# Compressed interaction network on one core: diagonal operand by DMA, sums split around the gathers

**Trace summary.** How to read it: one execution, slowest core, us unless ns; L and a number is a source line. 1 busy time by engine, 2 the same in 40 slices (tenths; PEclk the granted TensorE clock), 3 DMA queues, 4 the chain that set the end, 5 groups by cost and what they waited for, 6 DMA issues and landing times.

```text
span 810.3 us, 10086 instructions
## 1 busy us (share of the span) xinstructions
PE 694.2 (86%) x2894; PEld 514.0 (63%) x2894; DVE 492.8 (61%) x1258; ACT 465.5 (57%) x1607; POOL 525.6 (65%) x505
## 2 busy tenths in 40 slices
PE   0988978979989897878979989797887998879988
PEld 0765656656767665556658766565555875657867
DVE  2467874748644586774745567486674466748860
ACT  3365765665825755665662666655564376647961
POOL 3786684876844678484864558768484475855660
PEclk9999998998999998998999999999998999989998
DMA  6454303022030210304022040130304004030000
GB/s 183 119 159 162 108 4 114 4 55 63 20 100 2 71 47 16 101 3 115 4 62 56 3 114 3 43 75 3 115 3 116 3 3 114 4 115 2 0 1 1
DMA packets 35735, 46.32 MB, mean 57 GB/s; under 512 B 7328, under 2 KB 19983, under 8 KB 35552
## 3 DMA queue, kind: packets, MB, share of 16 engines
q1 hardware_dynamic: 29439, 41.75, 17.8%
q0 software_dynamic: 5664, 1.38, 2.0%
q10 hardware_dynamic: 576, 2.56, 0.9%
HBM read 40.41 MB, written 5.24 MB: 56 GB/s over the span
## 4 chain that ended last, share of the span: by engine, by line
POOL 37%; PE 23%; DMA 18%; issue 12%; DVE 6%; SPq 2%; ACT 1%; DVEq 0%; POOLq 0%
POOL eg L297 16%; POOL prod L315 6%; POOL prod L318 5%; DMA z<-x_by_field 5%; DMA x_by_field<-eg 5%; PE aux L615 5%; DMA eg<-tables,idx 5%; POOL prod L320 4%; PE ring L561 4%; PE ring L563 4%; PE ring L562 4%; POOL cur L322 4%; PE cur_ps L600 4%; DVE prod L486 3%; DVE prod L496 2%
## 5 line engine op out<-in xcount | busy, mean ns | idle before, releaser
L348 ACT ACTIVATE prod<-ring,xr 128x128 f32<-128x128 f32 x1472 | 415.2, 375 | 176.7 <-PE ring L563 169.6
L486 DVE SCALAR_TENSOR_TENSOR prod<-ring,xr,prod 128x128 f32<-128x128 f32 x1024 | 283.8, 342 | 172.3 <-PE ring L563 113.8
L561 PE MATMUL ring<-w1hi,chi 128*128 128x512 f32 (+1 forms) x640 | 317.4, 496 | 1.3 <-DVE clo L472 0.9
L563 PE MATMUL ring<-w1hi,clo 128*128 128x512 f32 (+1 forms) x640 | 256.1, 400 | 0.0
L562 PE MATMUL ring<-w1lo,chi 128*128 128x512 f32 (+1 forms) x640 | 255.8, 400 | 0.0
L297 POOL DMA_INDIRECT eg<-tables,idx x177 | 201.0, 1136 | 49.5 <-issue 49.2
L315 POOL TENSOR_TENSOR prod<-prod 128x512 f32<-128x512 f32 x64 | 90.8, 1418 | 188.2 <-DVE prod L496 188.2
L561 PEld LDWEIGHTS ring<-w1hi,chi 128*128 128x128 f32 x640 | 126.4, 197 | 56.5 <-issue 16.5
L562 PEld LDWEIGHTS ring<-w1lo,chi 128*128 128x128 f32 x640 | 126.0, 197 | 51.4 <-issue 25.0
L563 PEld LDWEIGHTS ring<-w1hi,clo 128*128 128x128 f32 x640 | 124.8, 195 | 27.9
L465 DVE TENSOR_TENSOR z<-z,a 120x1024 f32<-120x1024 f32 (+1 forms) x60 | 71.8, 1197 | 93.1 <-DMA z<-x_by_field 93.1
(11 more groups left out here) (60 smaller groups left out, 249.6 us busy)
## 6 DMA issues: line engine op xcount, KB each, us to landing
z<-x_by_field SPq DMA_DIRECT2D x105, 240.0 KB, 5.4
a<-x_by_field SPq DMA_DIRECT2D x15, 240.0 KB
x_by_field<-eg SPq DMA_DIRECT2D x30, 110.0 KB
eg<-tables,idx POOLq DMA_INDIRECT x177, 2.4
w_sb<-w SPq DMA_DIRECT2D x1, 2496.0 KB, 13.1
s_sb<-w ACTq DMA_DIRECT2D x3, 640.0 KB, 5.3
z<-x_by_field SPq DMA_DIRECT2D x14, 120.0 KB, 2.8
x_by_field<-eg SPq DMA_DIRECT2D x15, 100.0 KB
```

What stands on the lines that cost most here:

```text
L348: ins = nc.scalar.activation(prod[:, t % 2, FQ * k + i, :], bank(t, q)[:, i * H:(i + 1) * H], ACT.Copy, scale=xr[:, g % 2, n, f:f + 1])
L486: ins = nc.vector.scalar_tensor_tensor(out=v, in0=bank(t, q)[:, i * H:(i + 1) * H], scalar=xr[:, g % 2, n, f:f + 1], in1=v, op0=ALU.mult, ...
L561: nc.tensor.matmul(o, chi[:, g % 2, c], w1hi[:, w], start=True, stop=False)
L563: nc.tensor.matmul(o, clo[:, g % 2, c], w1hi[:, w], start=False, stop=True).then_inc(t_ready, 1)
```

**Starting point.**

| what | value |
|---|---|
| time, median of 3 runs | 806.7 us (806.14 to 815.25) |
| profiled execution: time, span | 812.23 us, 810.3 us |
| TensorE busy; mean granted clock | 694.2 us (86%); 0.949 |
| VectorE / ScalarE / GpSimd busy | 492.8 / 465.5 / 525.6 us |
| chain that ended last | GpSimd 37%, TensorE 23%, DMA 18%, issue 12% |
| gather, L297 (GpSimd) | x177, 1136 ns each |
| xbd, L308 (GpSimd) | x64, 754 ns |
| sums L315, L318, L320, L322 (GpSimd) | x64 each, 1418, 1286, 953, 675 ns |
| halves L496, L498 (VectorE) | x64 each, 1312, 647 ns |
| products, L486 (VectorE); L348 (ScalarE) | x1024, 342 ns; x1472, 375 ns |

**Task.**

```python
e = stack([tbl_f[ids[:, f]] for f in range(39)], axis=1)      # (512, 39, 16)
x0 = xk = e
for W in (f0, f1, f2):            # (39*39,128), (128*39,128), (128*39,128)
    z = einsum('bfd,bgd->bfgd', x0, xk).reshape(b, f * g, d)
    cur = einsum('bpd,pm->bmd', z, W)
    outs.append(cur); xk = cur
z = sum(concatenate(outs, axis=1), axis=-1)                   # (512, 384)
h = concatenate([z, dense_ctx], axis=1)                       # (512, 400)
h = maximum(h @ W_top1 + b_top1, 0)
h = maximum(h @ W_top2 + b_top2, 0)
y = h @ W_top3
```

**Modification.** xbd is no longer multiplied out of a mask on GpSimd: it is zeroed once, and eight DMAs a group write x into its diagonal blocks, sample by sample. GpSimd's first two sums of a tile run while the tile's products are made; then come the gathers (3, 3, 3, 2 a tile in place of 4, 4, 3, 0) and, after VectorE has joined the rest in three additions, the last two sums. The places of layer 0 that were used for the first group only now hold for all groups. Group 0's first half is loaded from two queues, and the first indices have an array of their own.

```diff
-Z_AFTER = (1, 3, 5, 7)
-L0_AT = (11, 14, 17, 20, 23, 26, 29)
-CHI_AFTER = 18
-CLO_AFTER = 12
-SUM_AFTER = 14
-R_AT, R_OUT_AFTER = 10, 6
+Z_AFTER = (9, 10, 11, 12)
+R_AT, R_OUT_AFTER = 20, 13
+L0_AT = (25, 27, 28, 30, 31, 33, 34)
+CHI_AFTER, CLO_AFTER, SUM_AFTER = 21, 14, 15
-H2_AT, H2_AFTER = 22, 13
-Y_AT, Y_AFTER = 26, 15
+H2_AT, H2_AFTER = 24, 14
+Y_AT, Y_AFTER = 28, 17
-GATHERS = (range(0, 4), range(4, 8), range(8, SLOTS), ())
+GATHERS = (range(0, 3), range(3, 6), range(6, 9), range(9, SLOTS))
-WARM = 24
+WARM = 20
...
+            def samples_apart(g):
+                u = g % 2
+                sp.wait_ge(aux_out, AUX["R" if g else "R half", g] + 1)
+                if g >= 2:
+                    sp.wait_ge(aux_mm, AUX["S", (g - 1) * GT - 1] + 1)
+                for b in range(TB):
+                    rows = slice(b * D, (b + 1) * D)
+                    sp.dma_start(xbd[rows, u, :, b, :], xr[rows, u, :, :]).then_inc(xbd_in[u], 16)
...
+            def early_sums(t):
+                v = prod[:, t % 2, :, :]
+                pool.wait_ge(dve_done, t * len(DVE_Q) + 2)
+                nc.gpsimd.tensor_tensor(v[:, 0:4, :], v[:, 0:4, :], v[:, 4:8, :], ALU.add).then_inc(pool_step, 1)
+                pool.wait_ge(pool_step, t * 3 + 1)
+                pool.wait_ge(dve_done, t * len(DVE_Q) + 3)
+                nc.gpsimd.tensor_tensor(v[:, 0:4, :], v[:, 0:4, :], v[:, 8:12, :], ALU.add).then_inc(pool_step, 1)
+
+            def last_sums(t):
+                v = prod[:, t % 2, :, :]
+                pool.wait_ge(joined, t + 1)
+                nc.gpsimd.tensor_tensor(v[:, 0:2, :], v[:, 0:2, :], v[:, 2:4, :], ALU.add).then_inc(pool_step, 1)
+                pool.wait_ge(pool_step, t * 3 + 3)
                 if t >= 2:
                     pool.wait_ge(aux_mm, AUX["S", t - 2] + 1)
...
+                nc.gpsimd.tensor_tensor(cur1[:, t % 2, :], v[:, 0, :], v[:, 1, :], ALU.add).then_inc(cur1_done, 1)
...
             for t in range(NT):
-                tile(t)
+                early_sums(t)
                 if t // GT + 2 < NG:
                     gather(t // GT + 2, GATHERS[t % GT])
+                last_sums(t)
...
-            def halve(t):
+            def join(t):
...
+                nc.vector.tensor_tensor(v[:, 12:16, :], v[:, 12:16, :], v[:, 16:20, :], ALU.add).then_inc(dve_step, 1)
+                dve.wait_ge(dve_step, t * 2 + 1)
                 dve.wait_ge(act_done, (t + 1) * len(ACT_Q))
+                nc.vector.tensor_tensor(v[:, 12:12 + n, :], v[:, 12:12 + n, :], v[:, 20:20 + n, :], ALU.add).then_inc(dve_step, 1)
+                dve.wait_ge(dve_step, t * 2 + 2)
+                dve.wait_ge(pool_step, t * 3 + 2)
+                nc.vector.tensor_tensor(v[:, 0:4, :], v[:, 0:4, :], v[:, 12:16, :], ALU.add).then_inc(joined, 1)
...
             def contract_d(t):
                 pe.wait_ge(aux_out, AUX["S", t])
                 pe.wait_ge(cur1_done, t + 1)
-                pe.wait_ge(xbd_done, t + 1)
+                g, n = divmod(t, GT)
+                pe.wait_ge(xbd_in[g % 2], (g // 2 + 1) * TB * 16)
```

More of the change, by code:

```diff
@@ L43 @@
 NSLOT = sum(min(FQ, NF - FQ * q) for q in ACT_Q)
-HALF = (NSLOT + 1) // 2
 HID1, HID2 = 512, 256
 ND = 16
-C_MASK, C_ID = 0, TB
-NC_CONST = C_ID + P
 PAIRS = [(0, 1), (1, 3), (3, 5), (5, 7)]
-Z_AFTER = (1, 3, 5, 7)
-L0_AT = (11, 14, 17, 20, 23, 26, 29)
-CHI_AFTER = 18
-CLO_AFTER = 12
-SUM_AFTER = 14
-R_AT, R_OUT_AFTER = 10, 6
+Z_AFTER = (9, 10, 11, 12)
+R_AT, R_OUT_AFTER = 20, 13
+L0_AT = (25, 27, 28, 30, 31, 33, 34)
+CHI_AFTER, CLO_AFTER, SUM_AFTER = 21, 14, 15
+HALF_Z_AFTER = (0, 1, 2, 3)
+HALF_R_AT, HALF_R_OUT_AFTER = 8, 5
+HALF_L0_AT = (7, 8, 9, 10, 11, 12, 13)
+HALF_CHI_AFTER, HALF_CLO_AFTER = 9, 6
 L2_AT, Z2_AFTER = 13, 7
 H1_AT, H1_AFTER = 16, 9
-H2_AT, H2_AFTER = 22, 13
-Y_AT, Y_AFTER = 26, 15
[L63 to L70, removed]
-GATHERS = (range(0, 4), range(4, 8), range(8, SLOTS), ())
+H2_AT, H2_AFTER = 24, 14
+Y_AT, Y_AFTER = 28, 17
+GATHERS = (range(0, 3), range(3, 6), range(6, 9), range(9, SLOTS))
 W1_PARTS = [(0, 10), (10, 20), (20, 30), (30, 39)]
-WARM = 24
+WARM = 20
 def fields(q):
@@ L106, in aux_order @@
         turn = g // TG - 1 if g % TG == 0 and g else None
[L107 to L112, removed]
+        for at in range(n * NQ, (n + 1) * NQ):
+            if at == R_AT and g + 1 < NG:
+                order.append(("R", g + 1))
+            if turn is not None:
+                order += [(x, turn) for x, a in (("L2", L2_AT), ("H1", H1_AT), ("H2", H2_AT), ("Y", Y_AT)) if a == at]
         if t:
@@ L118, with build @@
 AUX = aux_order()
-def build(nc, ids, table, consts, w0a, w0b, w1, w2, dense_t, wt1, bt1, wt2, bt2, wt3, out):
+def build(nc, ids0, ids, table, eye, w0a, w0b, w1, w2, dense_t, wt1, bt1, wt2, bt2, wt3, out):
     with ExitStack() as ctx:
@@ L147, in build @@
         w0_sb = sb("w0_sb", [KP, NJ * H])
-        cst = sb("cst", [P, NC_CONST])
-        mask = cst[:, C_MASK:C_MASK + TB]
-        ident = cst[0:KP, C_ID:C_ID + KP]
+        ident = sb("ident", [KP, KP])
         idx_raw = sb("idx_raw", [KP, 2, slots(NG - 1).stop], I32)
@@ L158, in build @@
         xr = sb("xr", [P, 2, GT, F1])
-        xbd = sb("xbd", [P, 2, F1, TB])
+        xbd = sb("xbd", [P, 2, GT, TB, F1])
         cur1 = sb("cur1", [P, 2, H])
@@ L201, in build @@
         dve_done = sem("dve_done")
-        halved = sem("halved")
+        joined = sem("joined")
+        dve_step = sem("dve_step")
         pool_step = sem("pool_step")
         cur1_done = sem("cur1_done")
-        xbd_done = sem("xbd_done")
+        xbd_zero = sem("xbd_zero")
+        xbd_in = [sem(f"xbd_in{i}") for i in range(2)]
         aux_mm = sem("aux_mm")
@@ L238, in _ @@
         def _(sp):
-            sp.dma_start(idx_raw[:, :, 0:2 * HSLOTS], ids[:, :, 0:2 * HSLOTS]).then_inc(idx_in, 16)
+            def samples_apart(g):
[6 more added lines that the diff above has]
+                    sp.dma_start(xbd[rows, u, :, b, :], xr[rows, u, :, :]).then_inc(xbd_in[u], 16)
+            sp.dma_start(idx_raw[:, :, 0:2 * HSLOTS], ids0).then_inc(idx_in, 16)
+            sp.wait_ge(idx_in, 16)
             sp.dma_start(w0a_st, w0a).then_inc(w0_in, 16)
             sp.dma_start(w0b_st, w0b).then_inc(w0_in, 16)
-            sp.dma_start(cst[:, :], consts).then_inc(const_in, 16)
-            sp.dma_start(idx_raw[:, :, 2 * HSLOTS:], ids[:, :, 2 * HSLOTS:]).then_inc(rest_in, 16)
+            sp.dma_start(ident[:, :], eye).then_inc(const_in, 16)
+            sp.dma_start(idx_raw[:, :, 2 * HSLOTS:], ids).then_inc(rest_in, 16)
             for h in range(2):
@@ L251, in _ @@
                 sp.wait_ge(half_out[h], COPIES * 16)
-                sp.dma_start(a3[:, 0, lo:hi], x_first(0, lo, hi)).then_inc(half_a3_in[h], 16)
+                if h:
+                    sp.dma_start(a3[:, 0, lo:hi], x_first(0, lo, hi)).then_inc(half_a3_in[h], 16)
                 for c, (j0, j1) in enumerate(PAIRS):
                     for j in range(j0, j1):
-                        sp.dma_start(z[:, 0, j, lo:hi],
-                                     x_dram[0, COPIES * j:COPIES * j + KP, lo:hi]).then_inc(half_b_in[h][c], 16)
+                        if h or j % 2 == 0:
+                            sp.dma_start(z[:, 0, j, lo:hi],
+                                         x_dram[0, COPIES * j:COPIES * j + KP, lo:hi]).then_inc(half_b_in[h][c], 16)
+            sp.wait_ge(xbd_zero, 1)
+            samples_apart(0)
             for g in range(1, NG):
@@ L270, in _ @@
                         sp.dma_start(z[:, u, j, :], x_dram[g, COPIES * j:COPIES * j + KP, :]).then_inc(b_in[u][c], 16)
+                samples_apart(g)
                 if g == 1:
@@ L331, in _ @@
             nc.gpsimd.tensor_tensor(idx[:, rest], idx_raw[:, 0, rest], idx_raw[:, 1, rest], ALU.add).then_inc(idx_done, 1)
-            nc.gpsimd.memset(wt1d_sb[:, :], 0.0).then_inc(padded, 1)
-            nc.gpsimd.memset(dt_sb[:, :], 0.0).then_inc(padded, 1)
             pool.wait_ge(idx_done, 2)
             gather(1, range(SLOTS))
-            pool.wait_ge(const_in, 16)
             for t in range(NT):
-                tile(t)
+                early_sums(t)
                 if t // GT + 2 < NG:
                     gather(t // GT + 2, GATHERS[t % GT])
+                last_sums(t)
         @block.scalar
@@ L361, in r_out @@
                     act.wait_ge(dve_done, (g - 1) * GT * len(DVE_Q))
-                    act.wait_ge(xbd_done, (g - 1) * GT)
+                    act.wait_ge(xbd_in[g % 2], g // 2 * TB * 16)
                 nc.scalar.activation(xr[:, g % 2, :, :],
@@ L376, in s_out @@
                 nc.scalar.activation(s_sb[:, t // (TG * GT) % 2, :, col(t):col(t) + TB],
-                                     aux[:, 0:F1 * TB].rearrange("p (f b) -> p f b", b=TB), ACT.Copy).then_inc(aux_out, 1)
+                                     aux[:, 0:F1 * TB].rearrange("p (b f) -> p f b", b=TB), ACT.Copy).then_inc(aux_out, 1)
             def z2_out(turn):
@@ L397, in y_copy @@
```

(55 more changed lines are left out.)

**After the run.** The kernel now needs 8.8% less time.

The kernel after takes 740.6 us (739.06 to 741.7), the kernel before beside it 811.0 us (806.14 to 817.73). The ratio is 0.9125, with a 95% interval of 0.9042 to 0.9209: 9% faster. The profiled execution of after took 741.2 us, with a span of 739.2 us and a mean granted clock of 0.995, where before it was 0.949.

The account below looks back on a forecast made before the run. The prediction took TensorE to bound the kernel, 694 us busy of 810. From 807 us it took 60 of idling, 16 of clock and 2 at the start, giving 729 us, with a range of 702 to 768.

Parts of the forecast that it names:

- the prediction's count: GpSimd needs 32 us a group of four tiles and VectorE about 32, against about 36 us of TensorE's work.
- TensorE bounds the kernel, and a stall before the sum matmul is GpSimd's doing.: TensorE is busy 694 of 810 us; its 50.5 us idle before line 609 come from GpSimd's gathers, product and sums.
- The transposes come later and 31 us of waiting go.: Line 579's transposes, 31.2 us idle for a3, come ten quads (7 us) later, more than the longest wait of 3 us.
- Of 81.7 us of idling, 60 go: TensorE's idling before the sum matmul and the transposes, 81.7 us together, falls by 60 us.
- The clock gives back 16 us.: A third to a half of the clock's loss of about 40 us, 16 us, comes back with the stalls.
- The loss of 40 us: TensorE's low clock costs about 40 us, 5% of the span.
- The start gains 2 us.: At the kernel's start the change gains about 2 us.
- xbd off GpSimd and early sums pay by GpSimd's time.: GpSimd loses xbd (0.75 us a tile); two of four sums (2.7 us) move ahead of the gathers.
- The way to the other side: VectorE's join waits for GpSimd's early sums, ring and z come late, each group loses 5 us: 815 us; slower: 0.04.

**Why the prediction came out right, and which of its steps failed.**

The main cause. The kernel before was not paced by TensorE but by a loop from one group to the next, and the later places of layer 0 opened it, that is, its products, matmuls and transposes now stand behind later quads. With the places alone changed the kernel took 750.4 us, ratio 0.9215, which is 7.9 of the 8.75 points of the whole change.

The loop can be read in the timeline of the kernel before. Below, z and a3 are the copies of x that DMAs bring for layer 0 (VectorE's products read z), and the halves are VectorE's two additions of a tile's products, on which GpSimd's sums wait. VectorE's instructions, with the idle time before them in brackets:

```profile
480.20 0.69 DVE L465 TENSOR_TENSOR z<-z,a 120x512 f32<-120x512 f32 x1 [6.31 <-DMA z<-x_by_field]
480.81 2.15 DVE L486 SCALAR_TENSOR_TENSOR prod<-ring,xr,prod 128x128 f32<-128x128 f32 x8
482.88 1.21 DVE L465 TENSOR_TENSOR z<-z,a 120x1024 f32<-120x1024 f32 x1
484.01 1.22 DVE L496 TENSOR_TENSOR prod<-prod 128x1024 f32<-128x1024 f32 x1
...
527.72 0.69 DVE L465 TENSOR_TENSOR z<-z,a 120x512 f32<-120x512 f32 x1 [6.92 <-DMA z<-x_by_field]
```

GpSimd, the first sum of the group's first tile and the last gather of its third:

```profile
485.30 1.54 POOL L315 TENSOR_TENSOR prod<-prod 128x512 f32<-128x512 f32 x1 [8.89 <-DVE prod L496]
...
516.73 0.98 POOL L297 DMA_INDIRECT eg<-tables,idx  x1 [0.30 <-issue]
```

and SyncE's queue:

```profile
519.59 1.14 SPq L262 DMA_DIRECT2D x_by_field<-eg  x3
523.07 0.78 SPq L267 DMA_DIRECT2D a<-x_by_field  x1
```

Go around it. With z landed VectorE goes on at 480.20; the halves of the first tile, which VectorE cannot reach before, let GpSimd start at 485.30 (5.1 us). GpSimd works through the sums of three tiles, two xbd and 11 gathers without a wait of note until 517.71 (32.4 us). The gathers land and the copy through DRAM begins at 519.59 (1.9 us), a3 is fetched at 523.07 (3.5 us), and the next group's z lets VectorE go on at 527.72 (4.6 us). That is 47.5 us, necessarily the distance from one start of z's product to the next; what counts is that no step between waits for anything outside the loop. The chain that ended last runs along these very steps from 480.20 to 527.72 and has no piece of TensorE in it. Behind the first group, and leaving out the groups with the tower, the first copies follow each other every 44.4 to 48.2 us (369.29 to 416.53, 471.95 to 519.59), 47.1 on average. By the prediction's count TensorE has about 36 us of work in a group; at full clock it is busy 37.2 (161.75 to 202.53 with the places alone). A part taken out of the loop shortens it by its own time: with xbd alone taken from GpSimd, two of 0.75 us in each turn, those distances are 45.6 us on average. While VectorE stood waiting for z (93.1 us in all) it held back the products and halves behind it in its queue, GpSimd stood idle 8.89 us for those halves, and then came late with everything after.

The Trainium skill says in "PSUM — Partial Sum Buffer", section "Engine vs sequencer instructions", that the queues of VectorE, ScalarE and GpSimd are strictly first in, first out. The trace agrees: GpSimd's 8.89 us end with a half that needed nothing of z but stood behind z's product.

With the places moved, VectorE asks for z some 19 us after the copy has begun (476.25 to 494.99 with the places alone), and in before z was there 8.1 us after it (519.59 to 527.72). Behind the first group VectorE no longer waits for z at all, and a group takes 40.7 us (476.25 to 516.90).

Step by step:

- "TensorE bounds the kernel, and a stall before the sum matmul is GpSimd's doing." The stall was GpSimd's, its lateness was not. With GpSimd's order and gathers untouched and only the places changed, this stall fell from 50.5 to 6.6 us. The step that failed is the reading of a busy share (86%) and of one wait's last link as the cause, instead of following the chain back; the page's own chain had GpSimd at 37% and DMA at 18%, together more than twice TensorE's 23%.
- "The transposes come later and 31 us of waiting go." The wait went, the time did not. With the transposes alone moved TensorE's wait for a3 fell from 31.2 to 0.2 us, and the kernel took 807.3 us, 0.7% less: the transposes are not in the loop. What moved the loop was, by the traces, z's product in VectorE's queue, which the prediction named only as a danger.
- "Of 81.7 us of idling, 60 go" (50.5 before the sum matmul, 31.2 before the transposes). TensorE's idle time fell by 38.4 us, of which 4.3 are the start's (the wait before the warm-up matmuls, 20.9 to 16.6), so 34 stand against the 60. The old stalls lost more than the 60, some 73 us (81.7 to 9.0), but a stall that the sum had not, TensorE before layer 0 waiting for VectorE's products, grew from 7.8 us to 43.4. It comes with the late places: it is 48.5 us with them alone.
- "The clock gives back 16 us." It gave back nearly all of 32.7: the same layer 1 in less busy time, at a clock of 0.995 for 0.949. With the places alone, and xbd as in before, TensorE's busy time fell as far (663.3 us). The loss of 40 us was taken on the whole span; on the 694 us that TensorE is busy, 5% are 35. The larger fault was to think that only a third to a half would return: behind the first group the remaining stalls are 1.9 us at most, and all but one were followed by full clock, so almost all did.
- "The start gains 2 us." Layer 1 begins 4.0 us earlier (33.40 to 29.38).
- "xbd off GpSimd and early sums pay by GpSimd's time." Alone, xbd by DMA gave 1.6%. The whole of GpSimd's rework, with the new start but the old places, gave 6.2% (764.3 us), because it shortens the loop: copies that followed each other every 47.1 us on average now do so every 41.3 to 44.3 (165.55 to 206.95), and VectorE still waits for z (116.0 us). With the places moved the rework is worth 5 us at most and not clear of noise (ratio 0.9125 with it, 0.9148 without), since the loop no longer sets the pace.
- The way to the other side, VectorE held up by GpSimd's early sums, hardly happened in the change: VectorE never waits for one, and only its first join runs somewhat longer on average than at best (796 ns for 678). It did happen when the gathers were put behind the last sums, where VectorE waits 12.5 us for the early sums: 773.6 us.

So the time fell near the middle of the range by luck, because errors cancelled: too much idling taken away, by 26 us, too little clock given back, by 17, and too little for the start, by 2. The sum took away 78 us and the span lost 71.1.

What stays open: VectorE's products were not moved apart from the matmuls and outputs of layer 0 that belong to them, so that it is z's product in VectorE's queue, and not these, is read from the traces. Whether the 43.4 us of waiting for z could be had by placing the products one quad earlier was not tried. It is argued from the rows only that VectorE makes them too late, as behind the first group it never waits for z's data in after.

**What to carry to other kernels.**

When an engine waits for data that its own late work helps to produce a group later, look for the loop: follow one wait back until you meet the same instruction again, and look whether any step on the way waited for something outside. If none did, and the distance repeats from group to group, that loop is the pace; a part taken out of it must shorten the distance by its own time. Here moving the wait for the data to a later place in the in-order queue was worth more (7.9%) than making GpSimd's share of the loop shorter (6.2%, the start included). Parts of a change that lift the same limit do not add: these two made 8.75% together.

**What the runs showed of the hardware.**

TensorE's lost clock weighed nearly as much as its lost time: 32.7 us against 38.4. In the kernel before, the stalls of 2.04 to 3.98 us were each followed by clock 0.50, for about 3.4 us after the one of 3.13 us, and those of 0.9 to 1.88 us by none. The kernel after still idles 43.4 us before layer 0 in pieces of at most 1.91 us; only that longest piece was followed by clock 0.50, and the mean stayed at 0.995.

An addition of VectorE with both operands in SBUF took 1.90 us in place of 0.56 while GpSimd added at the same time. The Trainium skill's page "SBUF — State Buffer", section "SBUF: two separate sides", calls the port pair that the two engines share an exclusive lock held for a whole instruction. The lengths agree with it: 1.90 us is about the 0.56 and GpSimd's 1.30 in a row (1.86). The starts alone do not tell who held the lock: VectorE's row begins at 505.22, 0.17 us before GpSimd's.
